# Cross-attention stage: halves of heads interleaved over two sets of PSUM banks, its keys and values loaded and spread in the stage before

## The diff under test

- C3 keeps two sets of banks apart: scores live in `ring` alone, everything else (transposes, queries, value products, output product) goes through `y_psum` in turn, with semaphores of its own.
- The order becomes a pipeline over halves: the scores and softmax of one half are interleaved, row tile by row tile, with the probability transposes and value products of the half before; the output product is taken per row tile.
- The multiplication of the probabilities by the inverse sums moves from DVE to POOL. The normalisation is cut in pieces (`moments`, `inverse`, `scale_rows`) placed between other DVE work.
- The masks shrink to 8 and 4x8 columns and are loaded with the constants; `ckv` is loaded by SP near the start of A3; POOL spreads batch 0 once A3's last score is done. The values are spread in 16 small operations per batch instead of 4 large ones.
- The first normalisation of C3 is done in A3's tail, between its dense residuals, in each of its four batches (used after the last).

```diff
 # PE, C3
+                def S(b, f):
+                    pe.wait_ge(c_ready, c_at["Q", b] + f + 1)
+                    pe.wait_ge(ck_ready, b * 4 + 2 * (f + 1))
+                    for t in range(T):
+                        k = b * 2 * T + f * T + t
+                        if k >= 4:
+                            pe.wait_ge(c_shifted, k - 3)
+                        mm3(ring[:, t, :], cut(cqT, slice(None), f, slice(t * P, (t + 1) * P)),
+                            cut(ckbd, slice(None), slice(f * 512, (f + 1) * 512)), True, True).then_inc(c_scores, 1)
...
+                TR3(0)
+                Q(0)
+                S(0, 0)
+                for b in range(B):
+                    S(b, 1)
+                    TO(b, 0)
+                    TR3(b + 1)
+                    if b < B - 1:
+                        Q(b + 1)
+                        S(b + 1, 0)
+                    TO(b, 1)
+                    dense(b)
+                pe.wait_ge(c_ready, c_groups)
 # ACT, C3
+                for b in range(B):
+                    for t in range(T):
+                        E(b, 1, t)
+                        hi(cpT[0][:, t % 2, :], c_at["TO", b, 0] + t)
+                    hi(coT[0][:, 0, :], c_at["TO", b, 0] + 4)
+                    TR_hi(b + 1)
+                    if b < B - 1:
+                        Q_hi(b + 1)
+                    for t in range(T):
+                        if b < B - 1:
+                            E(b + 1, 0, t)
+                        hi(cpT[0][:, t % 2, :], c_at["TO", b, 1] + t)
+                    hi(coT[0][:, 1, :], c_at["TO", b, 1] + 4)
 # DVE, A3's tail, after the residual of row tile t
+                        if t == 0:
+                            dve.wait_ge(x_done, xd0["A3"] + b * T + 1)
+                            moments(lambda i: x[:, i, :])
+                        elif t == 1:
+                            inverse(1e-6, True)
+                        elif t == 2:
+                            dve.wait_ge(x_done, xd0["A3"] + b * T + 3)
+                            dve.sem_inc(dve_passed, 1)
+                            scale_rows(0)
 # DVE, C3
+                for b in range(B):
+                    for t in range(T):
+                        shift(b, 1, t)
+                        if t:
+                            sums(b, 1, t - 1)
+                        T_lo(b, 0, t)
+                    sums(b, 1, T - 1)
+                    O_lo(b, 0)
+                    TR_lo(b + 1)
...
+                    elif b < B - 2:
+                        moments(lambda t: tile_of(b + 2, t))
+                        q_lo(b + 1, 0)
+                        inverse(1e-6, True)
+                        q_lo(b + 1, 1)
+                        scale_rows(b + 2)
+                    for t in range(T):
+                        if b < B - 1:
+                            shift(b + 1, 0, t)
+                            if t:
+                                sums(b + 1, 0, t - 1)
+                        T_lo(b, 1, t)
+                    if b < B - 1:
+                        sums(b + 1, 0, T - 1)
+                    O_lo(b, 1)
+                    for t in range(T):
+                        g = c_at["D", b] + t
+                        dve.wait_ge(c_full, g + 1)
+                        nc.vector.tensor_tensor(tile_of(b, t), y_psum[:, g % 4, :], tile_of(b, t), ALU.add).then_inc(c_ready, 1)
 # POOL, C3
+                def probabilities(b, f):
+                    for t in range(T):
+                        k = b * 2 * T + f * T + t
+                        pv = cpr[:, f * T + t, :].rearrange("p (h k) -> p h k", k=M)
+                        total = sm[:, t, :]
+                        pool.wait_ge(c_inverse, k + 1)
+                        nc.gpsimd.tensor_tensor(pv, pv, total.unsqueeze(2).to_broadcast([P, 8, M]),
+                                                ALU.mult).then_inc(c_prob, 1)
...
+                pool.wait_ge(ckv_loaded, 16 * 2)
+                pool.wait_ge(sc3_full, B * H3)
+                for f in range(2):
+                    spread_keys(0, f)
+                for f in range(2):
+                    spread_values(0, f)
```

More of the change, by code:

```diff
@@ L143, in build @@
         with scopes:
[L146 to L158, removed]
+            ckv = [sb(f"ckv_{n}", [P, 6 * MD], F32R, scopes) for n in ("hi", "lo")]
+            inner = ExitStack()
+            with inner:
+                q3 = sb("q3", [P, 4, SEQ], F32R, inner)
+                k3 = sb("k3", [P, 4, SEQ], F32R, inner)
+                v3 = [sb(f"v3_{n}", [P, 2, T, P], F32R, inner) for n in ("hi", "lo")]
+                p3 = sb("p3", [P, 4, SEQ], stack=inner)
+                pT3 = [sb(f"pT3_{n}", [P, 2, T, SEQ], F32R, inner) for n in ("hi", "lo")]
+                causal_r = sb("causal_r", [P, P], F32R, inner)
+                ident_r = sb("ident_r", [P, P], F32R, inner)
+                nm3 = sb("nm3", [P, H3], stack=inner)
+                sum3 = sb("sum3", [P, H3], stack=inner)
+                rec3 = sb("rec3", [P, H3], stack=inner)
+            ckbd = [sb(f"ckbd_{n}", [P, 1024], F32R, scopes) for n in ("hi", "lo")]
+            cvbd = [sb(f"cvbd_{n}", [P, 1024], F32R, scopes) for n in ("hi", "lo")]
             cqT = [sb(f"cqT_{n}", [P, 2, SEQ], F32R, scopes) for n in ("hi", "lo")]
@@ L230, in build @@
             e_ += {"K0": 0, "G": (B - 1) * T, "Q3": 0}.get(ph, B * T)
-        copied0 = {"A1": 0, "A2": 8 * B, "C3": 16 * B}
+        copied0 = {"A1": 0, "A2": 8 * B}
+        c_at, c_groups = {}, 0
+        for b in range(-1, B):
+            parts = [("TO", b, 0)] if b >= 0 else []
+            parts += [("TR", b + 1)] + ([("Q", b + 1)] if b < B - 1 else [])
+            parts += [("TO", b, 1), ("D", b)] if b >= 0 else []
+            for part in parts:
+                c_at[part] = c_groups
+                c_groups += {"TO": 5, "TR": 4, "Q": 2, "D": 4}[part[0]]
         def a_layout(last):
@@ L409, in _ @@
                         load_values(0, h // 2)
+                for i in range(2):
+                    sp.dma_start(ckv[i][:].bitcast(F32), t_in["ckv_scratch"][i]).then_inc(ckv_loaded, 16)
                 with sp.Fori(0, B - 1) as b:
@@ new lines, in spread_keys @@
+                def spread_keys(b, f):
+                    for i in range(2):
+                        keys = ckv[i][:, f * MD + b * M:f * MD + (b + 1) * M].bitcast(F32)
+                        nc.gpsimd.tensor_tensor(
+                            ckbd[i][:, f * 512:(f + 1) * 512].rearrange("p (q c) -> p q c", q=8),
+                            keys.unsqueeze(1).to_broadcast([P, 8, M]), mask_k[:].unsqueeze(2).to_broadcast([P, 8, M]),
+                            ALU.mult).then_inc(ck_ready, 1)
@@ new lines, in spread_values @@
+                def spread_values(b, f):
+                    for i in range(2):
+                        at = 2 * MD + b * MD + f * P
+                        values = ckv[i][:, at:at + P].bitcast(F32).rearrange("p (h c) -> p h c", c=16)
+                        for j in range(4):
+                            nc.gpsimd.tensor_tensor(
+                                cvbd[i][:, f * 512 + j * P:f * 512 + (j + 1) * P].rearrange("p (h c) -> p h c", c=16),
+                                values, mask_v[:, j, :].unsqueeze(2).to_broadcast([P, 8, 16]),
+                                ALU.mult).then_inc(cv_ready, 1)
@@ L897, in phase_C3, with bank_of, bank_free, TR3 @@
             def phase_C3():
-                start = seq0["C3"]
-                def Q(n, m, k0):
+                def bank_of(g):
+                    return y_psum[:, g % 4, :]
+                def bank_free(g):
+                    if g >= 4:
+                        pe.wait_ge(c_ready, g - 3)
+                def TR3(b):
+                    pe.wait_ge(xn_ready, xn0["C3"] + b)
+                    for k in range(KT):
+                        g = c_at["TR", b] + k
+                        bank_free(g)
+                        for t in range(T):
+                            last = nc.tensor.transpose(y_psum[:, g % 4, t * P:(t + 1) * P],
+                                                       xn[:, t, k * P:(k + 1) * P], ident[:])
+                        last.then_inc(c_full, 1)
@@ L907, in Q @@
                                        cut(xT, slice(None), k), k == 0, k == KT - 1)
[L908 to L915, removed]
-                        else:
[L917 to L959, removed]
+                        last.then_inc(c_full, 1)
+                def S(b, f):
[7 more added lines that the diff above has]
+                            cut(ckbd, slice(None), slice(f * 512, (f + 1) * 512)), True, True).then_inc(c_scores, 1)
@@ new lines, in TO @@
+                def TO(b, f):
+                    g = c_at["TO", b, f]
+                    for p in range(5):
+                        if p < 4:
+                            if p == 0:
+                                pe.wait_ge(c_prob, b * 2 * T + (f + 1) * T)
+                            bank_free(g + p)
```

(134 more changed lines are left out.)

145 lines of the change are left out of this document (41 added, 104 removed).

## The program it belongs to

```python
hidden_states = residual + attn_out            # end of the causal attention
ci = rms_norm(hidden_states, ln_post_cross_w)
cq = heads(ci @ cq_w, NH, CHD)                 # 512 x 512 @ 512 x 256, each batch
ckv = encoder_outputs @ ckv_w
ck, cv = jnp.split(ckv, 2, axis=-1)
ck, cv = (heads(ck, NH, CHD), heads(cv, NH, CHD))
cctx = sdpa(cq, ck, cv, causal=False)          # softmax over 64 keys
cctx = cctx.transpose(0, 2, 1, 3).reshape(b, l, CC)
hidden_states = hidden_states + cctx @ cdense_w
mi = rms_norm(hidden_states, ln_post_attn_w)   # start of the MLP
```

## The kernel as it stood

| | us |
|---|---|
| median of three executions | 3174.2 |
| the profiled execution, its own time | 3170.18 |
| its span | 3168.3 |
| PE / DVE / ACT / POOL busy in it | 2739.0 / 1628.4 / 815.3 / 695.6 |
| C3 in it (last A3 residual written, to TensorE dense again in Ml) | 2413.57 to about 2668 |

### Profiler output for the unedited kernel

The page is one execution under the profiler, slowest core; times in us unless marked ns, Lnnn a source line. Parts: engine busy times, 40 slices in busy tenths (PEclk is TensorE's granted clock), DMA queues, the critical chain, the costliest instruction groups (busy, mean ns, idle before and its releaser), DMA issues.

```text
span 3168.3 us, 38970 instructions
## 1 busy us (share of the span) xinstructions
PE 2739.0 (86%) x12882; PEld 2238.7 (71%) x12883; DVE 1628.4 (51%) x3491; ACT 815.3 (26%) x1720; POOL 695.6 (22%) x760
## 2 busy tenths in 40 slices
PE   6988888989998888999998987888886567999977
PEld 5867776777776676777776766777774455888866
DVE  4577666433336666532334664776686765322221
ACT  3222222111112222211111122765672222111111
POOL 6310000700040000420042004443353213200530
PEclk9888888999998988999999998999998788999999
DMA  7300000300010001210011335322331001100211
GB/s 236 107 17 14 7 13 24 90 11 0 0 43 14 14 13 37 61 33 0 0 50 44 113 112 181 118 91 74 99 103 40 14 0 37 33 0 0 67 34 53
DMA packets 153567, 158.07 MB, mean 50 GB/s; under 512 B 44800, under 2 KB 94592, under 8 KB 153472
## 3 DMA queue, kind: packets, MB, share of 16 engines
q1 hardware_dynamic: 106112, 114.33, 12.2%
q10 hardware_dynamic: 47232, 42.42, 4.0%
q0 software_dynamic: 128, 0.13, 0.0%
HBM read 117.52 MB, written 39.32 MB: 50 GB/s over the span
## 4 chain that ended last, share of the span: by engine, by line
PE 63%; DVE 15%; issue 11%; POOL 7%; ACT 2%; DMA 1%; ACTq 0%; DVEq 0%; POOLq 0%
PE ring L507 13%; PE ring L509 13%; PE ring L508 12%; PE y_psum L507 8%; PE y_psum L508 7%; PE y_psum L509 7%; POOL p L471 6%; PE ring L529 1%; DVE bst L1374 1%; DVE pT_lo L1350 1%; DVE oT_lo L1350 1%; DVE mx L1811 1%; DVE sm L1800 1%; DVE sc L1575 1%; DVE xT_hi L1436 1%
## 5 line engine op out<-in xcount | busy, mean ns | idle before, releaser
L439 POOL TENSOR_SCALAR wa_hi<-stage 128x512 fp32r<-128x512 f32 x154 | 102.3, 664 | 1819.6 <-PE ring L509 1259.4
L507 PE MATMUL ring<-xT_hi,wa_hi 128*128 128x512 f32 x764 | 312.4, 409 | 91.2 <-DVE sc L1575 41.5
L509 PE MATMUL ring<-xT_hi,wa_lo 128*128 128x512 f32 x764 | 307.3, 402 | 0.0
L508 PE MATMUL ring<-xT_lo,wa_hi 128*128 128x512 f32 x764 | 307.3, 402 | 0.0
L1656 DVE CAST hT_hi<-hf 128x512 fp32r<-128x512 f32 x128 | 59.8, 467 | 476.5 <-PE y_psum L509 457.6
L507 PEld LDWEIGHTS ring<-xT_hi,wa_hi 128*128 128x128 f32 x764 | 149.6, 196 | 130.5 <-DVE sc L1575 42.3
L471 POOL TENSOR_TENSOR p<-p,rec 128x128 f32<-128x128 f32 (+3 forms) x256 | 183.8, 720 | 237.2 <-DVE rec L1751 235.0
L1160 ACT ACTIVATE hf<-ring 128x512 f32<-128x512 f32 x128 | 76.5, 598 | 602.1 <-PE ring L509 531.6
L441 POOL TENSOR_TENSOR wa_lo<-stage,wa_hi 128x512 fp32r<-128x512 f32 x154 | 209.0, 1357 | 12.8
L509 PEld LDWEIGHTS ring<-xT_hi,wa_lo 128*128 128x128 f32 x764 | 149.5, 196 | 33.9
L508 PEld LDWEIGHTS ring<-xT_lo,wa_hi 128*128 128x128 f32 x764 | 150.1, 196 | 32.1
(11 more groups left out here) (309 smaller groups left out, 7235.0 us busy)
## 6 DMA issues: line engine op xcount, KB each, us to landing
stage<-in_weights SPq DMA_DIRECT2D x228, 256.0 KB, 2.6
q<-scratch_q SPq DMA_DIRECT2D x128, 128.0 KB, 2.6
k<-scratch_k SPq DMA_DIRECT2D x128, 128.0 KB, 2.7
x<-in_x ACTq DMA_DIRECT2D x4, 1024.0 KB, 6.4
scratch_v<-v_out_hi ACTq DMA_DIRECT2D x16, 256.0 KB, 2.0
scratch_v<-v_out_lo ACTq DMA_DIRECT2D x16, 256.0 KB, 2.1
scratch_q<-qk_out_hi ACTq DMA_DIRECT2D x16, 256.0 KB, 2.3
scratch_q<-qk_out_lo ACTq DMA_DIRECT2D x16, 256.0 KB, 2.5
```

What stands on the lines that cost most here:

```text
L507: nc.tensor.matmul(o, l[0], r[0], start=first, stop=False)
L508: nc.tensor.matmul(o, l[0], r[1], start=False, stop=False)
L509: return nc.tensor.matmul(o, l[1], r[0], start=False, stop=last)
```

## Expected

VectorE was taken to bound the cross-attention; entry 24, three batches of 53 and last batch 36 sum to 219 us against 254, about 34 us less, all on the path. Forecast 3140 us, range 3122 to 3160.

## Measured

The edit saved 0.7% of the run time.

The changed kernel took 3152.5 us (median of four executions, 3146.1 to 3153.2) against 3172.0 us for the kernel before (four executions, 3169.2 to 3179.2). The ratio is 0.993, with a 95% interval of 0.9909 to 0.9952: faster, by 19.5 us, 57% of the forecast gain of 34 us.

A forecast was written before the change was run, and what follows sets the result against it.

The forecast's parts named there:

- That VectorE bounds the stage: Cross-attention, middle batch: VectorE busy 42.46 of 57.00 us, TensorE only 35.63, GpSimd 10.40.
- The size of the stage: Cross-attention: entry, three batches and last batch sum to 219 us against 254, about 34 us less.
- 5 + 15 + 14: Cross-attention savings: entry some 24 us from 28.9, 15 us off three batches, last batch about 36 us instead of 50.
- Entry and first batch: Cross-attention start: entry some 24 us with transposes, queries and one half's scores, then a batch of about 53 us.
- the middle batches: Cross-attention between entry and last batch: about 53 us a batch from the engines' orders, where about 58 before.
- the last at 36: Last cross-attention batch: first half's scores already done, no shifts beside the second half, about 36 us instead of 50.
- The product's price: Middle batches: probability product leaves VectorE, eight of 0.74 us, 5.9 us a batch; GpSimd perhaps 1.3 us each.
- The new waits: Middle batches: VectorE idles about 0.45 us a tile behind ScalarE, 3.6 a batch; exposed output product 4 to 8 us.
- the saving would arrive whole: Cross-attention: about 34 us less, all on the path, as nothing else runs then.
- free there: Causal attention's tail: the first normalisation costs nothing, as VectorE is busy only 6.58 of 23.57 us.
- The prediction's way to slower: Cross-attention: low TensorE clock, longer handovers, GpSimd slowing VectorE; 65 us a batch, stage 260, kernel 3180; chance of slower 0.05.

## Looking back

### Why the forecast of the stage held, and part of the gain did not arrive

The main cause of the measured outcome: VectorE bounded the cross-attention, and the change took work off it. The stage fell from 253.3 to 219.8 us; VectorE's busy time in it fell from 181.2 to 153.6 us and its idle time from 72.1 to 66.2. So 27.6 of the 33.5 us are work that left VectorE, above all the product of the probabilities with the inverse sums, and 5.9 are waits. Outside the stage the changed kernel's trace took 16.6 us more, so the trace was 16.9 us shorter; the kernel's median fell by 19.5 us.

With that product moved to GpSimd and nothing else changed, the stage fell to 226.3 us (-27.0) and the kernel to 3142.5 us, 30 us under the kernel before and 10 under the whole change. With the new order alone the stage fell by 18.9 us in the fastest of eight executions, and the kernel's median by 10; VectorE was as busy as before, and its idle time fell to 53.5 us. With everything but the product's move the stage fell by 26.1. The parts do not add, because the product had filled VectorE's waits in the new order: with it moved away as well, VectorE waits 12.5 us more for ScalarE's copies. With the product gone, the order over halves adds nothing (227.6 us against 226.3), and the earlier entry 7.8 us, of which the causal attention took 4.1 back.

- **That VectorE bounds the stage** was right. It is busy 42.5 of 57 us a batch before, and taking the product (0.74 us a tile) from it took 27.0 us from the stage, at the same order: its busy time fell by 24.9 us and its idle time by 2.0. TensorE's granted clock rose too, from 0.76 to 0.83 in the stage, but a faster TensorE can show only in VectorE's idle time, and that fell by 2.0 us in sum.
- **The size of the stage** was right: 219 us forecast, 219.8 measured. (254 less 219 is 35; the 34 us of the forecast are the sum of its parts, 5 + 15 + 14.) Entry and first batch were put at 24 + 53 us and took 76.2; the middle batches at 53 and took 52.1 and 56.7; the last at 36 and took 34.8. The third batch is longer; in it the normalisation stands in one piece ahead of the low parts of the queries, and the first probability tile behind them waits 3.3 us, where it waits 1.2 in the batches before.
- **The product's price** was put at 5.9 us a batch; alone it gave 27.0 us in four, 6.7 a batch, as the wait for the reciprocal went as well. On GpSimd it takes 1.04 us, not 1.3.
- **The new waits** were named rightly. Behind ScalarE VectorE waits 0.35 us a tile (0.45 forecast) in three tiles of each interleaved four, but 1.2 to 1.6 us in the first and 3.3 once, so 4.5 to 7.0 us a batch where 3.6 were forecast; this kind of wait was 20.5 us in the stage before and is 20.9 after. For the output product it waits 5.5 to 6.6 us in each of the first three batches (4 to 8 forecast). What was not seen is that this exposed product is the largest wait of the stage. With the next scores computed ahead of it and two shifts placed in it, the stage took 196.9 us.
- **The step that failed is that the saving would arrive whole.** The prediction placed the first normalisation in the causal attention's tail, "so it is free there", and put all 34 us on the path. It was free where it stands, but VectorE's first instruction behind the loop's turn came 2.4 us after the last one ahead of it, instead of 0.14 us, at three turns. The causal attention grew from 449.2 to 455.3 us; with the normalisation in the last batch alone (and the transfers of keys and values moved) it was 448.3, and the kernel took 3139.9 us. Of these 12.6 us less than the change, 7.0 are the causal attention; for the rest no cause is shown.
- **Also not in the sum:** the handover to the MLP. Before, its first matmul started 2.7 us before the last residual was written; now TensorE waits for all residuals and starts 0.35 us after it, so 3 us go back. Another 2 us go in the last stage: from the MLP's first matmul to the end it was 504.0 and 504.1 us in the two traces with the old order and 505.8 to 506.3 us in the six with the new one. Its cause stays open.
- **The 5.3 us before the causal attention** are not shown to be the change's. It began at 1964.3 us before and at 1969.6 after, but over the kernels that share the change's code up to there at 1960.4 to 1975.0 us.
- **The prediction's way to slower** had three parts: TensorE at the low clock, longer handovers, and GpSimd slowing VectorE. All three showed, at a smaller price. The clock stood at 0.64 to 0.76 in the first three batches, though a batch took 52 to 57 us and not the 65 feared. GpSimd's multiplications slowed four scalings of VectorE by 2.4 us in all. With the output product covered by other work, the clock rose to 0.89 and 0.93 in the middle batches. By the Trainium skill, "TensorE: Matmul & The Clock Gate", section "Loop structure matters more than you think", the loop nest decides whether matmuls stay at full clock. The traces agree as far as they go: at 592 matmul records in the stage either way, the other order took the stage's clock from 0.75 to 0.87.

### What to carry to other kernels

Where one engine bounds a stage, move its cheapest movable operation to an idle engine first, and measure that alone before building a pipeline around it: here one product was worth 27 us of the stage, and the reordering beside it nothing more, until its own largest wait was covered as well (3131.7 us for the kernel, against 3142.5 with the product alone). Whether the old order could have been improved in the same way was not tested. A pipeline that fills one wait exposes what had been hidden behind it, so follow the work that you displace (here the output product) and ask what covers it now. Work that is "free" in another stage's idle time has to be checked at that stage's edges, in its loop's turn and in the first matmul of the stage behind.

### What the runs showed of the hardware

- With 25 more instructions in a loop's body on VectorE, near its end, the first instruction of the next pass came 2.4 us after the last one of this pass, with no wait in the profile; in the shorter body it was 0.14 us. The gap was 2.3 to 2.5 us at all three turns of each of the three kernels with the longer body (tails of 32.6 to 33.9 us for 30.7). What causes it was not tested.
- TensorE's granted clock in this stage did not follow the amount of matmuls: at 592 records of them it was 0.75 with VectorE's waits at the output product and 0.87 with them covered; at 604 it was 0.76 before and 0.83 with the product moved to GpSimd.
- Operations of VectorE were longer beside multiplications on GpSimd. Scaling a 128x512 tile took 0.48 us alone and up to 1.33 us beside them, though some beside them were not slowed; in the kernel before, three of 32 probability products took 1.08 us instead of 0.69.
- GpSimd spread a key tile (128x512) in 1.27 us with a full mask and in 1.04 us with a mask of 8 columns that is broadcast.
